# Read-back of projected pixels in the first layer: one semaphore for each band of tiles in place of one for all

### Which function is being tuned?

```python
x_proj = x_nhwc @ w_in + b_in
x1 = gelu(layernorm(depthwise_conv3x3(x)))
offset = x1 @ w_off + b_off
mask = softmax((x1 @ w_mask + b_mask).reshape(N, H, W, G, P), axis=-1)
...
val = samp(y0i, x0i, wy0 * wx0) + samp(y0i, x1i, wy0 * wx1) + samp(y1i, x0i, wy1 * wx0) + samp(y1i, x1i, wy1 * wx1)
out = (val.reshape(n, G, Ho, Wo, P, GC) * m).sum(axis=4)
out = out @ w_out + b_out
y = batchnorm(out)
return y * sigmoid(y)
```

### Which lines change?

The one semaphore of the read-back becomes eight, one for each band. The sums of each band wait for the six transfers of that band, in either pass; before, the sums of the first band waited for all 48. The order and number of transfers and products are as before.

```diff
     S = {n: signal(k, "ws_" + n) for n in
-         ("turned", "at", "spread", "b_act", "b_dve", "xw", "sums", "half", "mixed", "y", "gated", "gate", "added", "moments")}
+         ("turned", "at", "spread", "b_act", "b_dve", "sums", "half", "mixed", "y", "gated", "gate", "added", "moments")}
+    XW = [signal(k, f"ws_xw{ty}") for ty in range(NTY)]
...
-    LOADS = NTX0 * NTY * 16
+    LOADS = NTX0 * 16
...
                 if ty == 0:
                     pe.wait_ge(S["b_act"], SLOTS * (b + 1))
                     pe.wait_ge(S["b_dve"], SLOTS * (b + 1))
-                    pe.wait_ge(S["xw"], LOADS * (b + 1))
+                pe.wait_ge(XW[ty], LOADS * (b + 1))
                 if ty >= 2:
                     pe.wait_ge(S["mixed"], n - 1)
...
                         sp.dma_start(xw(ty, t, slice(0, 2)).rearrange("p h c -> p (h c)"), rows[:, TW * t:TW * t + VW, :])\
-                            .then_inc(S["xw"], 16)
-            sp.wait_ge(S["xw"], 2 * LOADS)
+                            .then_inc(XW[ty], 16)
+            for ty in range(NTY):
+                sp.wait_ge(XW[ty], 2 * LOADS)
```

### What did one profiled run look like?

One profiled execution on the slowest core, in us unless ns is written; L12 is line 12 of the kernel. 1 busy time (PEld: TensorE's weight loads), 2 busy tenths in 40 slices (PEclk: granted clock), 3 DMA queues, 4 the chain that ended last, 5 costly groups with the idle time before them and its releaser, 6 DMA issues. The chain is left out here.

```text
span 1339.1 us, 31514 instructions
## 1 busy us (share of the span) xinstructions
PE 1143.8 (85%) x13280; PEld 610.0 (46%) x13280; DVE 872.9 (65%) x1188; ACT 651.5 (49%) x1108; POOL 643.8 (48%) x465
## 2 busy tenths in 40 slices
PE   3976896969479999999999578899999999999658
PEld 1443485834236666666666342233333333334323
DVE  3787953678856666667664678556767676666623
ACT  1657134645547677767765270244444444455310
POOL 2000000022257767767775030388888888888400
PEclk9985597979669999999999785799999999998869
DMA  4100212212155554555552032000000000010003
GB/s 93 24 1 26 52 56 70 59 26 54 35 162 159 167 156 158 169 163 153 163 161 63 1 65 77 1 1 2 1 1 1 2 1 2 1 67 16 0 19 72
DMA packets 59804, 83.80 MB, mean 63 GB/s; under 512 B 21911, under 2 KB 44056, under 8 KB 58888
## 3 DMA queue, kind: packets, MB, share of 16 engines
q1 hardware_dynamic: 59496, 81.43, 21.0%
q10 hardware_dynamic: 160, 0.30, 0.1%
HBM read 66.62 MB, written 12.10 MB: 59 GB/s over the span
## 5 line engine op out<-in xcount | busy, mean ns | idle before, releaser
L2263 POOL TENSOR_TENSOR arena_sb<-arena_sb 128x768 f32<-128x768 f32 x168 | 323.7, 1927 | 122.1 <-ACT arena_sb L2224 101.8
L2224 ACT ACTIVATE arena_sb<-ps 128x768 f32<-128x768 f32 x216 | 174.8, 810 | 245.3 <-PE ps L2153 243.1
L2278 DVE TENSOR_REDUCE arena_sb<-ps 128x4 f32<-128x1536 f32 x108 | 189.0, 1758 | 127.7 <-PE ps L2120 125.9
L2153 PE MATMUL ps<-arena_sb 33*64 33x384 f32 x1728 | 188.1, 504 | 11.4 <-ACT arena_sb L2224 5.4
L2165 PE MATMUL ps<-arena_sb 64*64 64x384 f32 x1728 | 169.2, 490 | 3.4 <-ACT arena_sb L2231 3.4
L1632 PE MATMUL ps<-arena_sb 120*64 120x216 f32 x1536 | 165.4, 355 | 0.6 <-DVE arena_sb L1756 0.6
L1782 POOL TENSOR_SCALAR xp_sb<-xp_sb 128x384 f32<-128x384 f32 x69 | 103.0, 1493 | 92.8 <-ACT xp_sb L1681 90.9
L2120 PE MATMUL ps<-arena_sb 32*128 32x384 f32 x864 | 114.9, 607 | 11.2 <-DVE arena_sb L2278 5.2
L1751 DVE TENSOR_TENSOR arena_sb<-ps,arena_sb 120x384 f32<-120x384 f32 x216 | 119.9, 555 | 2.5 <-ACT arena_sb L1688 2.5
L1632 PEld LDWEIGHTS ps<-arena_sb 120*64 120x64 f32 x1536 | 101.8, 137 | 41.7 <-ACT xp_sb L1681 14.9
L1698 ACT ACTIVATE xp_sb<-ps 128x432 f32<-128x432 f32 x192 | 102.4, 533 | 28.0 <-PE ps L1632 28.0
(11 more groups left out here) (248 smaller groups left out, 1646.3 us busy)
## 6 DMA issues: line engine op xcount, KB each, us to landing
xn_sb<-far_hats SPq DMA_DIRECT2D x96, 270.0 KB
arena_sb<-far_hats SPq DMA_DIRECT2D x48, 270.0 KB
arena_sb<-pixel_major SPq DMA_DIRECT2D x96, 120.0 KB, 3.9
xp_sb<-projected SPq DMA_DIRECT2D x72, 60.0 KB
far_hats<-xp_sb SPq DMA_DIRECT2D x24, 162.0 KB
pixel_major<-arena_sb SPq DMA_DIRECT2D x24, 108.0 KB
projected<-arena_sb SPq DMA_DIRECT2D x12, 208.0 KB
x_sb<-in_x SPq DMA_DIRECT2D x4, 576.0 KB, 8.1
```

Of the source, the lines that this page charges most:

```text
L2153: mm = pe.matmul(p_scores(g)[64 * i:64 * i + 64, h, :], kp[own, key:key + 64], qp[own, PIX * b2 + CH * ib:PIX * b2 + CH * ib + CH], start= ...
L2224: act.activation(pt[g % SLOTS].rearrange("p (h n) -> p h n", h=2), p_scores(g), ACT.Exp)\
L2263: pool.tensor_tensor(acc, first, pt[g % SLOTS], ALU.add).then_inc(S["pool_added"], 1)
L2278: v.tensor_reduce(part.rearrange("p (a u j) -> p a u j", a=3, u=NB)[:, a, :, jc], p_m(m), AX.X, ALU.max)\
```

### How long did it take before?

| what | value |
|---|---|
| median time | 1339.34 us (1337.37 to 1342.71) |
| the profiled execution, its own time | 1340.9 us |
| its span in the profile | 1339.1 us |
| PE (TensorE matmul) busy | 1143.8 us, 85% |
| DVE (VectorE) busy | 872.9 us, 65% |
| ACT (ScalarE) busy | 651.5 us, 49% |
| POOL (GpSimd) busy | 643.8 us, 48% |
| mean granted TensorE clock | 0.898 |
| DMA queue of the hardware, share of 16 engines | 21.0% |
| `window_sums`, the function changed | about 176 to 281 us of the span |

### Faster or slower?

New time over old: 0.9888, so faster.

The kernel after takes 1325.87 us (median of 4 runs, 1324.21 to 1328.95), the kernel before 1340.65 us in the same comparison (4 runs, 1337.37 to 1342.71). The ratio is 0.9888, with a 95% interval of 0.9861 to 0.9914: 14.8 us, or 1.1%, faster. The prediction was 1325.3 us.

A forecast was written before the change was run, and what follows sets the result against it. A transfer, and neither TensorE nor another engine, was taken to bound the kernel where the change acts. The wait's 11.6 us and the clock's 2.4 made 14.0 off 1339.3, giving 1325.3 us, range 1321 to 1330.

The forecast's parts named there:

- The wait: First pass, between spreads and sums: sums begin at 204.7 instead of 216.30, so 11.6 us go.
- The clock behind the gap: First pass, two slow bands behind the gap: 7.10 us become about 4.7 at the higher clock, 2.4 us more.
- The second pass: Its sums start near 246.7, last transfer lands by 254.6; waiting for all would lose 8 us, by bands nothing.
- The cost of the added waits: Seven added waits in each pass: their cost is small beside the gain.
- The way to end slower: Second pass: without the pause the clock falls, 15 to 19 us of spreads take twice as long, 1344 us; slower 0.01.
- What was behind the layer: All behind the layer starts at its end, set by these sums, and moves up whole.
- SyncE's pace of issue: Read-back queue: 36 transfers issued in 28.73 us, 0.80 each; all 48 issued by 214.6, the last landing by 216.3.

### Why was the prediction right?

The main cause of the 14.8 us is the wait itself. In each pass TensorE first makes the sampling matrices (the *spreads*) and then multiplies the pixels read back with them, band by band (the *sums*). Before, TensorE stood 12.71 us in the first pass until the last of 48 transfers had landed, though its first band needs six. After, that gap is 1.12 us, for ScalarE's copy of the last spread matrix. With the eight semaphores kept but all awaited at the first band, the gap was back at 12.72 us and the time at 1339.5, against 1340.8 before.

**The wait: 11.6 us predicted.** The bands land in order, 4.8 us apart, and are wanted 2.7 us apart from 204.7 us on, so the last lands ahead of its turn. This held: no sums in the kernel after wait for a transfer. Measured, the gap shrank by 11.59 us (12.71 to 1.12), and the term was right.

**What the prediction had no term for: 1.6 us.** The first sums come 13.2 us earlier after the function's first issue (40.03 to 26.83), 1.6 more than the gap gave. The spreads took 16.69 us in both kernels; it is the turning of weights ahead of them that took 8.26 us instead of 9.88, at a granted clock of 1.00 instead of 0.84. Before, such a difference was hidden under the read-back, since the last transfer set the start of the sums; now it counts. That it is the change's doing is not shown: with waits by band in the first pass alone the turning took 9.88 us again in the profiled execution. What set that clock was not settled.

**The clock behind the gap: 2.4 us predicted.** The stretch from the first sums to the second pass's spreads went from 24.57 to 23.28 us, so 1.29 were had. This is the term that was too large for the kernel after: a pause of 0.92 us that no wait explains stands in its second band and takes part of it back. For the clock alone the size was right: with products filling the gap of the kernel before, the stretch took 22.02 us, or 2.5 less. In the time of the whole kernel no run shows that part: with the gap filled it took 1341.1 us, and 1338.9 with waits by band in the second pass as well, both within the noise of the kernel before. The Trainium skill, in "TensorE: Matmul & The Clock Gate", section "What's actually happening", has an idle array at 1.2 GHz and a busy one at 2.4. The trace agrees: 0.54 was granted over the gap, and the first 48 products behind it took 2.15 us against 1.20. That is not the whole of it here: between 245 and 250 us of the kernel before, 0.66 was granted while TensorE was busy 5.00 of 5.00 us.

So the total came out partly by luck. In the function, 11.6 us of the wait, 1.3 of the clock and 1.6 from the turning of weights make the 14.45 measured, where 11.6 and 2.4 made the 14.0 predicted: the term that was too large and the one that was missing nearly cancel.

**The second pass: nothing given back.** The prediction said that the second read-back starts only 4 us earlier while its sums start 14 us earlier, and that waiting for all there would lose 8 us. This was the point on which the sum hung, and it was right in kind and a little small. With waits by band in the first pass alone, a wait of 10.3 us opened in the second, with slow first bands behind it, and the kernel took 1335.3 us: 5.4 us of gain instead of 14.8. It was small because the last transfer landed later than reckoned: in that kernel SyncE's last twelve issues took 11.4 us in the first pass and 9.9 in the second, where the kernel before needed 9.5 in each. The sums would have begun at 246.8, as predicted (246.7). By bands in the second pass alone the time was 1340.5, as before. The halves of the change need each other.

**The cost of the added waits: small.** With 96 more satisfied waits the function took 90.46 us against 90.49.

**The way to end slower, a lower clock in the second pass,** did not come about: the stretch of its spreads took 19.82 us, 19.80 before, at a granted clock of 0.91 in both.

What was behind the layer moved up whole, as predicted: the function got 14.45 us shorter, and the medians of the whole kernel differ by 14.8.

The prediction took SyncE's pace of issue as the limit of the landing without proof. It is so: with half of the transfers issued by GpSimd and still one wait for all, everything was issued in 19 us instead of 38, the gap was gone, and the time was 1324.9 us. The wait by band and the faster issue remove the same gap, and both together took 1324.7.

Why each band needs a semaphore of its own, and not a lower count on the shared one, is stated by the Trainium skill in "DMA: Bandwidth & Descriptors", section "Why a DMA increments its semaphore by 16 and not by 1": with several transfers in flight on one semaphore, its count can reach one transfer's share before that transfer has fully landed. Lower counts on one semaphore were not tried here.

### What carries over to other kernels?

When a stage waits for a long list of transfers, compare the pace at which they land with the pace at which they are used; if the last lands before its turn, waiting piece by piece removes the whole gap, and the pieces may not be coarse (two groups instead of eight kept about 70% of the gain: 1329.7 us). Carry the earlier start forward to the next place that waits for the same queue: a wait that costs nothing before may be only 2 us from costing something, and half of such a change can lose most of its gain. (The 2 us are an estimate: in the second pass of the kernel before the last issue ended at 256.8, and with the 1.7 us to landing of the first pass it landed at 258.5, ahead of the sums at 260.7.) If the DMA engines are mostly idle (0.26 here) while one queue issues without a break, sharing the issue with an idle engine is the other way out.

### What did the runs show of the hardware?

- A transfer of 60 KB to 120 partitions takes 0.80 us to issue on SyncE (28.73 us for 36) and 0.59 on GpSimd (10.54 us for 18). On one queue they kept the DMA engines busy 0.26 to 0.29 of a window, at 75 to 83 GB/s; on two, 0.67 and 187 GB/s.
- Transfers stood in no product's way: with the two queues at 187 GB/s the spreads ended 25.7 us after the first issue, as in the kernel after.
- How long TensorE had stood idle does not by itself tell the speed of the first band behind it: 48 products took 1.20 us behind 2.77 us of idle time, 1.79 behind 3.63, and 2.15 behind 3.92 and 12.7. But behind pauses of about 1.1 us they took 1.20 us in the kernel after and 2.15 in the one with waits by band in the first pass alone, and 96 took 3.81 in the second pass of the one with two groups, against 2.19. What lowered the clock there is open.
- The granted clock also falls with TensorE busy without a break: 0.66 over 245 to 250 us of the kernel before and 0.50 over the same stretch of the one with 24 unused products in its gap, both busy 5.00 of 5.00 us with spreads.
- The pause named "issue" in the second band of the first pass, 0.92 us in the kernel after, stands in the same place in the five kernels whose first sums follow the spreads at the higher clock (0.36 to 1.17 us). It is missing where there is a gap, and also in the one with waits by band in the first pass alone, which has no gap there but slow first sums. SyncE's longest issue of the read-back took 1.55 us in the first pass of the kernel after and 1.27 in the second, where most take 0.75. That the gap had hidden some loading of the program would fit, but was not tried.
